# Layer-norm statistics of h by ScalarE sums, aggregation of u placed behind the next W0 product, and another order of the weight preparation, in a two-layer graph network on one core

**Profiler page.** The page is one execution under the profiler, slowest core; times in us unless marked ns, Lnnn a source line. Parts: engine busy times, 40 slices in busy tenths (PEclk is TensorE's granted clock), DMA queues, the critical chain, the costliest instruction groups (busy, mean ns, idle before and its releaser), DMA issues.

```text
span 2377.3 us, 43678 instructions
## 1 busy us (share of the span) xinstructions
PE 2316.5 (97%) x11540; PEld 1351.0 (57%) x11540; DVE 2092.8 (88%) x5035; ACT 1371.2 (58%) x2349; POOL 1349.5 (57%) x985
## 2 busy tenths in 40 slices
PE   5799999999999999999999999999999999999996
PEld 3455555555555555555655655655655555555552
DVE  5889989888998989989889898888998989899885
ACT  4455555655555555555555555556556556555554
POOL 3555556555556556556556556556565565565563
PEclk9999999999999999999999999999999999999998
DMA  5133333333223223223323323323322332332312
GB/s 190 41 81 84 76 84 85 76 79 89 75 75 93 75 71 97 75 71 95 78 71 89 84 71 89 84 71 82 87 75 77 81 86 75 86 83 76 82 44 62
DMA packets 328776, 192.96 MB, mean 81 GB/s; under 512 B 276720, under 2 KB 293120, under 8 KB 328640
## 3 DMA queue, kind: packets, MB, share of 16 engines
q1 hardware_dynamic: 328384, 190.90, 31.6%
q0 software_dynamic: 256, 0.79, 0.1%
HBM read 90.97 MB, written 33.55 MB: 52 GB/s over the span
## 4 chain that ended last, share of the span: by engine, by line
PE 94%; DVE 0%; issue 0%; ACT 0%; DMA 0%; SPq 0%; DVEq 0%; ACTq 0%
PE uy_ps L681 9%; PE uy_ps L682 9%; PE uy_ps L687 9%; PE xw_ps L474 5%; PE l_ps L474 5%; PE xw_ps L480 5%; PE l_ps L480 5%; PE xw_ps L475 5%; PE l_ps L475 5%; PE hx_ps L502 3%; PE hx_ps L503 3%; PE hx_ps L506 3%; PE hy_ps L502 2%; PE hz_ps L506 2%; PE hz_ps L503 2%; PE hy_ps L506 2%
## 5 line engine op out<-in xcount | busy, mean ns | idle before, releaser
L681 PE MATMUL uy_ps<-w_hi,zT 128*128 128x512 f16 x1024 | 391.0, 382 | 4.3 <-DMA zT<-z_lo 3.5
L682 PE MATMUL uy_ps<-w_lo,zT 128*128 128x512 f16 x1024 | 389.6, 380 | 0.0
L389 POOL TENSOR_TENSOR S<-gxB 128x256 f32<-128x256 f32 x64 | 63.1, 987 | 406.8 <-issue 406.8
L687 PE MATMUL uy_ps<-w_hi,zT 128*128 128x512 f16 x1024 | 242.6, 380 | 0.0
L474 PE MATMUL xw_ps<-w_hi,xT_hi 128*128 128x512 f32 x512 | 221.1, 432 | 0.1
L474 PE MATMUL l_ps<-w_hi,xT_hi 128*128 128x512 f32 x512 | 214.9, 420 | 0.0
L433 POOL TENSOR_SCALAR stage_a<-v_all,dn 128x512 f32<-128x512 f32 x128 | 210.8, 1647 | 0.0
L432 POOL TENSOR_TENSOR stage_a<-x,b_all 128x512 f32<-128x512 f32 x128 | 176.8, 1381 | 59.4 <-DVE stage_a L1364 45.5
L419 POOL TENSOR_TENSOR h<-h,b_all 128x512 f32<-128x512 f32 x64 | 82.5, 1290 | 220.6 <-ACT h L935 220.6
L475 PE MATMUL xw_ps<-w_lo,xT_hi 128*128 128x512 f32 x512 | 204.6, 400 | 0.0
L810 ACT ACTIVATE z_hi<-h,nbh,sdh 128x1024 f16<-128x1024 f32 x128 | 158.4, 1237 | 77.5 <-DVE nbh L1340 75.1
(11 more groups left out here) (197 smaller groups left out, 6643.5 us busy)
## 6 DMA issues: line engine op xcount, KB each, us to landing
x_in<-in_x_pair SPq DMA_DIRECT2D x128, 512.0 KB, 3.6
out<-stage_a SPq DMA_DIRECT2D x128, 256.0 KB, 2.3
adj_in<-in_adj_pair SPq DMA_DIRECT2D x128, 128.0 KB, 2.2
stage_a<-in_W0T SPq DMA_DIRECT2D x4, 512.0 KB, 6.5
stage_a<-in_W2T SPq DMA_DIRECT2D x4, 512.0 KB, 9.3
zT<-z_hi SPq DMA_TRANSPOSE x128, 3.3
zT<-z_lo SPq DMA_TRANSPOSE x128, 3.2
h<-in_W1T SPq DMA_DIRECT2D x2, 512.0 KB, 8.9
```

Source lines behind the costliest of these rows:

```text
L681: nc.tensor.matmul(uy_ps[:, :], zT[:, s, 0, k, :], w2_hi[:, k, :], start=(k == 0), stop=False)
L682: nc.tensor.matmul(uy_ps[:, :], zT[:, s, 0, k, :], w2_lo[:, k, :], start=False, stop=False)
L687: done = nc.tensor.matmul(uy_ps[:, :], zT[:, s, 1, k, :], w2_hi[:, k, :], start=False, stop=(k == KH - 1))
```

**Old kernel.**

- time, median of 3 runs: 2378.67 us (2376.2 to 2379.35)
- profiled execution: 2379.06 us, span 2377.3 us, mean granted clock 0.993
- busy: PE, DVE, ACT, POOL: 2316.5 us (97%), 2092.8 (88%), 1371.2 (58%), 1349.5 (57%)
- the chain that ended last: PE 94%
- DMA traffic: 192.96 MB, mean 81 GB/s

**Task.**

```python
# layer 0
agg = (adj @ x) / max(adj.sum(-1), EPS)
x   = layernorm(x + relu(concat([x, agg]) @ W0.T))
# layer 1: H = (adj != 0), Be and Dn are inverse degrees
conv = lambda x, W, b: Dn * (H @ (Be * (H.T @ (x @ W.T)))) + b
h = relu(conv(x, W1, b1))                # 1024 wide
h = (h - mean(h)) * rsqrt(var(h) + 1e-5) * gamma + beta
y = conv(h, W2, b2)
x = layernorm(x + (y + x))
```

**Patch.**

1. h's statistics: ACT's relu also sums h; DVE makes the negative mean from the sum in one small operation (`negate_mean_h`); ACT makes a second pass over h, the squares of h minus the mean with their sum (`squares_h`), written to `z_hi` as scratch; `root_h` takes the variance from that sum. The bn_stats and bn_aggr of h on DVE are gone.
2. The first two passes of u's aggregation for the even graph move from the end of an iteration to the next one, behind `xw_high_passes`.
3. Weight preparation: on DVE `scale_incidence` of the first graph stands before `weights_low` of W0; ACT's `w1_bound` stands behind `xw_high(i + 1)` of iteration 0 and `w2_bound` behind it; `w1_weights_high` and `weights_low` of W1 move from iteration 0 to iteration 2; `make_v` and `spread_max(0)` go to the end of iteration 0 on PE, `spread_max(1)` to the beginning of iteration 2. T4N gets a buffer of its own (`beta_rows`), and POOL fills `beta_rows` first.
4. `warm_up` gives PE 14 products of constants at the start and 16 after the first `make_G`.

```diff
-                        "p (k n) -> p k n", n=D), T4N: T_diff[:, :, :]}
+                        "p (k n) -> p k n", n=D), T4N: beta_rows[:, :, :].rearrange("p k n -> p (k n)").rearrange("p (k n) -> p k n", n=D)}
...
             pool.wait_ge(T_made, 3)
-            pool.wait_ge(w_lo_done, W1_AT + 4)
+            pool.wait_ge(v_ready, 1)
             nc.gpsimd.tensor_tensor(w1_block[T4N], w1_block[B21], w1_block[T2], ALU.subtract).then_inc(T_made, 1)
...
# PE
+            def warm_up(count):
+
+                for _ in range(count):
+                    nc.tensor.matmul(hx_ps[:, 0:P], ones[:, :], ones[:, :], start=True, stop=True)
+
+            pe.wait_ge(consts, 5)
+            warm_up(14)
             pe.wait_ge(ident_made, 1)
 
             def iteration(i, e):
                 if within(i, GRAPHS):
                     xw_high_passes(i)
                 if within(i - 6, GRAPHS):
+                    aggregate_u_high(i - 6, 2 * ((e + 1) % 4))
                     aggregate_u_low(i - 6, 2 * ((e + 1) % 4))
                 if within(i, GRAPHS):
                     l0_high_passes(i)
                     transpose_adj(i)
                     xw_low_passes(i)
+                if is_first(i - 2):
+                    spread_max(1)
...
-                if is_first(i - 2):
-                    make_v()
...
-                if is_first(i - 2):
-                    spread_max(1)
...
-                if is_first(i):
-                    spread_max(0)
...
                 if within(i + 2, GRAPHS):
                     make_G(i + 2, 0)
+                if is_first(i + 2):
+                    warm_up(16)
+                if is_first(i):
+                    make_v()
+                    spread_max(0)
                 if within(i - 4, GRAPHS):
                     w2_low_passes(i - 4, 0)
                 if within(i - 2, GRAPHS):
                     product_3(i - 2)
                     product_7(i - 2)
-                if within(i - 4, GRAPHS):
-                    aggregate_u_high(i - 4, 2 * ((e + 2) % 4))
...
# ACT
-                nc.scalar.activation(h[:, s, :], h[:, s, :], ACT.Relu).then_inc(h_relued, 1)
+                if later(n, 1):
+                    act.wait_ge(mvh_done, n)
+                nc.scalar.activation(h[:, s, :], h[:, s, :], ACT.Relu, accum_out=sum_h[:, 0:1]).then_inc(h_relued, 1)
+
+            def squares_h(n, s):
+                act.wait_ge(mvh_done, n + 1)
+                if later(n, 1):
+                    act.wait_ge(z_lo_done, n)
+                    act.wait_ge(z_transposed[1 - s], transposes(n - 1, 1 - s))
+                nc.scalar.activation(z_hi[:, :], h[:, s, :], ACT.Square, bias=mvh[:, 0:1],
+                                     accum_out=sum_h[:, 1:2]).then_inc(sth_done, 1)
...
+                if is_first(i - 2):
+                    w1_weights_high(0, 4)
                 if within(i - 4, GRAPHS):
                     scale_u3(i - 4, 2 * ((e + 2) % 4) + 1)
+                    squares_h(i - 4, 0)
...
+                if is_first(i - 2):
+                    w1_weights_high(4, 7)
...
+                if within(i - 4, GRAPHS):
+                    squares_h(i - 3, 1)
+                if within(i - 2, GRAPHS):
+                    sums_high(i - 2)
...
                 if is_first(i):
-                    w1_weights_high(4, 7)
+                    w2_bound()
...
# DVE
-            def stats_h(n, s, a):
+            def negate_mean_h(n):
                 dve.wait_ge(h_relued, n + 1)
-                nc.vector.bn_stats(sth[:, a, :], h[:, s, a * BANK:(a + 1) * BANK]).then_inc(sth_done, 1)
-
-            def aggregate_h():
-                nc.vector.bn_aggr(mvh[:, :], sth[:, :, :].rearrange("p a b -> p (a b)")).then_inc(mvh_done, 1)
+                if later(n, 1):
+                    dve.wait_ge(nbh_done, n)
+                nc.vector.tensor_scalar_mul(mvh[:, 0:1], sum_h[:, 0:1], -1.0 / DH).then_inc(mvh_done, 1)
...
                 if within(i - 4, GRAPHS):
                     sum_u3(i - 4)
+                    negate_mean_h(i - 4)
...
+                if is_first(i - 2):
+                    weight_scale(1)
+                    w2_columns()
+                    weights_low(W1_AT, W1_AT + 4)
...
+                    weights_low(W1_AT + 4, W2_AT)
...
+                if within(i + 2, GRAPHS):
+                    scale_incidence(i + 2, 0)
+                if is_first(i + 2):
+                    weights_low(0, W1_AT)
...
+                if is_first(i):
+                    weight_scale(0)
+                    copy_v()
+                    w2_top()
+                    spread_top(1)
```

More of the change, by code:

```diff
@@ L159, in two_layer_graph_kernel @@
         st1 = sb("st1", [P, 6])
-        sth = sb("sth", [P, HALVES, 6])
+        sum_h = sb("sum_h", [P, 2])
         mv0 = sb("mv0", [P, 2])
@@ L360, in _ @@
             pool.dma_start(scales[:, :, :], gamma_beta.rearrange("p (a k) -> p a k", a=2)).then_inc(scales_loaded, 16)
+            pool.wait_ge(scales_loaded, 16)
+            for k in range(KH):
+                nc.gpsimd.tensor_scalar_mul(beta_rows[:, k, :], ones[:, :], scales[:, 1, k:k + 1]).then_inc(
+                    beta_spread, 1)
             for j in range(PIECES):
@@ L795, in relu @@
                     act.wait_ge(hBb_done, n + 1)
-                nc.scalar.activation(h[:, s, :], h[:, s, :], ACT.Relu).then_inc(h_relued, 1)
-            def root_h(n):
+                if later(n, 1):
+                    act.wait_ge(mvh_done, n)
+                nc.scalar.activation(h[:, s, :], h[:, s, :], ACT.Relu, accum_out=sum_h[:, 0:1]).then_inc(h_relued, 1)
+            def squares_h(n, s):
                 act.wait_ge(mvh_done, n + 1)
[L800 to L806, removed]
                 if later(n, 1):
@@ L809, in z_high, with root_h @@
                     act.wait_ge(z_transposed[1 - s], transposes(n - 1, 1 - s))
+                nc.scalar.activation(z_hi[:, :], h[:, s, :], ACT.Square, bias=mvh[:, 0:1],
+                                     accum_out=sum_h[:, 1:2]).then_inc(sth_done, 1)
+            def root_h(n):
+                act.wait_ge(sth_done, n + 1)
+                if later(n, 1):
+                    act.wait_ge(nbh_done, n)
+                nc.scalar.activation(sdh[:, 0:1], sum_h[:, 1:2], ACT.Sqrt, bias=eps_scaled[:, :],
+                                     scale=PART_SCALE ** -2 / DH).then_inc(sdh_done, 1)
+            def z_high(n, s):
+                act.wait_ge(nbh_done, n + 1)
+                act.wait_ge(sth_done, n + 1)
                 nc.scalar.activation(z_hi[:, :], h[:, s, :], ACT.Identity, bias=nbh[:, :], scale=sdh[:, 1:2]).then_inc(
@@ L993, in iteration @@
                     x1_high(i - 1, 1)
+                if is_first(i - 2):
+                    w1_weights_high(0, 4)
                 if within(i - 4, GRAPHS):
                     scale_u3(i - 4, 2 * ((e + 2) % 4) + 1)
+                    squares_h(i - 4, 0)
                 if within(i, GRAPHS):
                     adjT_high(i)
-                if is_first(i):
-                    w1_bound(0)
-                    w1_bound(1)
                 if within(i - 4, GRAPHS):
@@ L1005, in iteration @@
                     xT_high(i + 1, 2 * (e % 2) + 1)
[L1006 to L1010, removed]
                 if within(i - 4, GRAPHS):
@@ L1025, in iteration @@
                     gxA_high(i - 2)
+                if is_first(i - 2):
+                    w2_weights_high()
+                if within(i - 2, GRAPHS):
                     gxB2_high(i - 2)
@@ L1030, in iteration @@
                     adjT_high(i + 1)
+                if within(i - 4, GRAPHS):
+                    squares_h(i - 3, 1)
                 if within(i - 2, GRAPHS):
                     sums_high(i - 2)
-                if is_first(i - 2):
-                    w2_weights_high()
-                if within(i - 2, GRAPHS):
                     scale_e1(i - 2, 2 * ((e + 3) % 4))
@@ L1045, in iteration @@
                 if is_first(i):
-                    w1_weights_high(0, 4)
+                    w1_bound(0)
+                    w1_bound(1)
+                    w1_bound(2)
+                    w1_bound(3)
                 if within(i - 4, GRAPHS):
@@ L1339, in shift_h @@
                 dve.wait_ge(rsh_done, n + 1)
-                nc.vector.scalar_tensor_tensor(out=nbh[:, :], in0=mvh[:, 0:1], scalar=-1.0, in1=sdh[:, 1:2],
+                nc.vector.scalar_tensor_tensor(out=nbh[:, :], in0=mvh[:, 0:1], scalar=1.0, in1=sdh[:, 1:2],
                                                op0=ALU.mult, op1=ALU.mult).then_inc(nbh_done, 1)
@@ L1452, in iteration @@
                     sum_u3(i - 4)
+                    negate_mean_h(i - 4)
                 if within(i - 6, GRAPHS):
                     residual1(i - 6, 0, 2 * ((e + 1) % 2), 2 * ((e + 1) % 4))
[L1455 to L1459, removed]
                     stats1(i - 6, 0)
-                if within(i - 4, GRAPHS):
-                    aggregate_h()
                 if within(i - 2, GRAPHS):
```

(37 more changed lines are left out.)

**Forecast.** The prediction took PE to bound the kernel, busy for 2045.77 of 2050 us in the loop. Its savings of 4 + 6 + 3.5 + 1, some 14 us, gave 2364 us, with a range of 2350 to 2379 us.

**After the run.** New time over old: 0.9933, so faster.

| | before | after |
|---|---|---|
| time, median of 4 runs | 2377.43 us (2375.87 to 2379.35) | 2361.31 us (2360.57 to 2362.46) |
| ratio, 95% interval | | 0.9933 [0.9917, 0.9948] |
| profiled execution; its span | 2379.06 us; 2377.3 us | 2361.58 us; 2359.5 us |

The account below looks back on a forecast made before the run.

Parts of the forecast that it names:

- the head: Before the loop, where PE idles: earlier first product, shorter other waits and a higher clock save 13.5 us.
- the drain: At the kernel's end: the shorter DVE queue gives about 1 us.
- moves work between two engines that PE does not wait for: In the loop: 163.3 us of bn_stats leaves DVE, ACT gains a 158 us second pass; nothing expected.
- u's aggregation behind the next W0 product: In the loop: moving u's aggregation was expected to gain nothing, with some risk.
- the first product: In the head: incidence ahead of W0's low parts lets the first W0 product start at about 9.8 us, saving 4.
- the other waits: In the head: waits of 5.6 us and 6.7 us (adjT_lo) behind weight steps now elsewhere; 6 us saved after give-back.
- the clock: In the head: warm-up and fuller PE work raise the 0.89 clock by about half the loss, 3 to 4 us.
- the give-back: In iteration 2: the first W1 product may wait for W1's preparation, returning half of 12.3 us, 6 us.
- The strongest way to the other side: In 64 pairs: squares before S's high parts and DVE's relu wait cost PE 0.5 us each; 2397 us, slower chance 0.11.

**Why the prediction had the right time for partly wrong reasons.**

The measured 2361.31 us lies near the forecast of 2364 us and inside its range of 2350 to 2379 us, but the largest term was missing and others were too large. The forecast's 14 us were 13.5 in the head, 1 in the drain and nothing in the loop. The runs showed 14.5 us in the loop, about 7 in the head and a loss of 3.9 in the drain. That these add up to nearly the forecast is luck.

**The main cause: less work on VectorE in the loop.** The forecast said that the change "moves work between two engines that PE does not wait for" and expected nothing from it in the loop. This is the step that failed: PE does wait for VectorE there, by starting late. The loop's pair of graphs went from 35.89 to 35.63 us, 14.5 us over 56 pairs, the larger part of the gain. Changing the statistics alone, in a kernel that already had the new weight preparation and keeps u's aggregation at its old place, took the time from 2372.16 to 2362.55 us and the pair from 35.89 to 35.65 us. Shortening only the bn_stats of h in the kernel before (64 columns in place of 512), with nothing moved to ScalarE, gave 35.73 us a pair and 2369.32 us against 2378.68. So VectorE's relief alone, without any other work or order on ScalarE, brings 9.3 of the loop's 14.5 us. For the rest it is likely but not shown, since no run separates it from the other parts of the new statistics. The way it acts can be read in the trace. PE's aggregation of u needs u_lo, the low part of u, which VectorE makes. Before, u_lo ended at 1307.68 us, 0.11 us after PE had room for u's aggregation, and the aggregation started 0.25 us late; in the kernel after with the aggregation at its old place it started on time. Three of four pairs of the kernel before had this late start of 0.26 us. In every fourth, behind the loop's jump back, the first W0 product came another 0.27 us late, and the profile does not say why. With the new statistics both are gone; with the shortened bn_stats the second one stays. That the VectorE operations ahead of u_lo are stretched by GpSimd was read from the traces and not tested by a run.

**Why the profile of before hid it.** The forecast took 2045.77 busy us of 2050 for a loop with at most 4 us to be had. Busy time is made of modelled matmul lengths that overlap (0.38 us long, 0.22 us apart), so a late start of 0.25 us leaves 0.09 us of idle time, and the one behind the jump back leaves next to none. Over 230 to 2260 us the idle time fell by 4.2 us, while the shorter pairs gained 14.5. The Trainium skill says in "Trainium Kernel Development and Optimization", Performance Expectations: matmul busy time is a bad metric of how close a kernel is to its bound, because matmuls are pipelined. The trace agrees: PE was busy for 2025.77 of 2030 us there, 99.8%, and the pairs still became 0.7% shorter. The start-to-start distances, or the period of a marker that every graph has, show the gap at once.

**u's aggregation behind the next W0 product** (its first two passes moved from the end of an iteration into the next one). The forecast gave it nothing. In the full change it is worth 1.2 us: 2362.55 us without it, 2361.31 with it, and the ratios, 0.993 [0.9913, 0.9946] and 0.9933 [0.9917, 0.9948], cannot be told apart. Alone on the kernel before it is worth 9.4 us (2379.34 to 2369.99 us), because it removes the same late start by giving u_lo more time. The two parts overlap: whichever comes first takes most of it. Of the loop's 14.5 us the new statistics bring 13.7 without the move (2009.93 to 1996.21 us for 56 pairs) and 5.5 on top of it (2000.93 to 1995.46). The move alone leaves 0.4 us in every fourth pair, behind the loop's jump back, where VectorE, still loaded, restarts about 2.5 us after its last instruction. At one such place a transpose that needs adj_norm starts 0.22 us late and the product that makes G, which needs adjT_lo, another 0.27 us.

**The head.** 13.5 us were forecast, of which 4 for the first product, 6 for the other waits and 3.5 for the clock; the new preparation and the warm-up alone gave 7.2 us (2379.34 to 2372.16). The first product did start early, at 10.22 us in place of 14.44, and the residual of graph 0 came 7.7 us earlier (29.38 to 21.70). By graph 1 it was 14.6 us (42.05 to 27.45), but by graph 2 only 3.5 (64.07 to 60.53), and W1's preparation now stands in between: from 50 to 70 us VectorE is busy for 19.96 of 20 us (12.01 before) and PE for 12.52 (18.55 before). By graph 15 the gain is 7.2 us. So the give-back was foreseen, but taken for 6 us; from graph 1 on it was 11 at graph 2 and 7.4 at graph 15.

**The clock.** This term of 3.5 us was wrong. The granted clock from 14 to 110 us was 0.89 before and 0.88 after. The warm-up products did bring the first W0 products from a distance of 0.43 us to one of 0.23, that is from the lower to the higher level of 1.2 and 2.4 GHz. But without them the kernel takes 2361.42 us against 2361.31, and the residual of graph 0 starts at 21.70 us with them and without: the faster first products did not bring it forward.

**The drain.** Forecast 1 us shorter, it is 3.9 us longer (69.2 to 73.1 us behind the last residual of layer 0). The squares use z_hi as scratch, so they wait for the transposes that read it, and everything behind the root waits with them, PE for 6.03 us at one place (3.49 with a buffer of their own). Writing the squares to a buffer of their own brought the drain back to 69.7 us and the kernel to 2358.31 us.

**The strongest way to the other side**, squares and the wait for the relu that make PE wait 0.5 us in each pair, did not come: with them every pair from graph 15 on takes 35.63 us, the shortest in any kernel measured. ScalarE had room, 58% busy before and 65% after.

What stays open: a kernel with u's aggregation moved and the new weight preparation, but the old statistics, was not run; from the parts measured alone (9.4 and 7.2 us) one would estimate about 2363 us, so by this estimate the new statistics add only some 2 us to these two (5.5 us gained in the loop, 3.9 lost in the drain). That the pair behind the jump back is the slow one because of VectorE's pause there was read from the trace and not tested, and in the drain it wasn't separated how much each of the waits behind the root costs.

**What to carry to other kernels.**

Where PE looks 99% busy, take the period of a marker instruction or the distances between matmul starts, not the busy time: here 14.5 us in the loop hid in late starts of about 0.26 us, of which the profile showed 4.2 us as idle. An engine that is 88% busy and feeds PE with little time to spare can be on the path in some iterations, and unloading it paid here though no wait was shown. A pass that wrote its unneeded output into a buffer still being read cost nothing in the full loop (35.63 us a pair with and without) and 3.4 us in the drain; give such an output a buffer of its own.

**What the runs showed of the hardware that was not expected.**

- A VectorE operation on 128x1 elements (dn from dsum and dcol) took 1.21 us where it started at 1303.85, beside a GpSimd operation that ran from 1303.77 to 1305.04, and 0.21 us where it started at 1289.37, beside one from 1288.18 whose row ended at 1289.45. The Trainium skill states in "SBUF — State Buffer", SBUF: two separate sides, that VectorE and GpSimd share a port pair that is locked for a whole instruction, also for a VectorE operation with two SBUF inputs, if the GpSimd operation reads SBUF. The trace agrees: the long one ended at 1305.06, with the GpSimd operation, and the 50 of 128 long ones of this kernel (over 0.4 us) all ended 0.02 us after one. So what an operation costs depends on how the two engines fall against each other: dn took 599 ns on average in the kernel before and 283 ns in the kernel after, the normalised adjacency 286 ns in the kernel before, 771 ns in the kernel after and 765 ns with narrow bn_stats. The long ones of the adjacency, about half, ended 0.08 to 0.09 us after a GpSimd operation too.
- At the loop's back edge VectorE stood still for up to 2.6 us with no releaser (13 times, 31.9 us in all before; 22.9 us after).
- A bn_stats of 64 columns still takes 211 ns, against 679 ns for 512: an eighth of the columns costs a third of the time.
